# Cross-attention with a routed feed-forward on one core: expert tiles in two stages, the mask added by TensorE, up weights fetched per tile, the shared expert by tanh

## The chip, the cores and the metric

The kernel runs on one core of a Trainium2 chip. The metric is the device time of one execution in microseconds (us). A core has five engines with an instruction stream each: PE (TensorE, matrix products), DVE (VectorE), ACT (ScalarE), POOL (GpSimd) and SP (SyncE, which here only issues DMAs). They meet through semaphores. An engine runs its instructions in the order in which they are written, and a waiting instruction holds up all behind it.

## The reference

Four batches (B) of 512 rows (S) of width 128 (D), a context of 32 rows per batch, 16 heads of width 8, 8 routed experts of hidden width 256 and one shared expert. All is float32.

```python
x = x + xattn(layernorm(x), ctx, ctx, mask)        # scores/sqrt(128) + mask * -1e9, softmax over 32 keys
h = layernorm(x).reshape(-1, 128)                  # 2048 rows
logits = h @ router_w.T + router_b
top_vals, top_idx = top_k(softmax(logits), 2)      # weights normalized over the two
out = sum over the two experts e of weight_e * (silu(h @ w_up[e].T) @ w_down[e].T)
out = out + silu(h @ shared_w_up.T) @ shared_w_down.T
x = x + out
```

## The kernel before, in words

The work on a batch falls into four tiles of 128 rows. A dictionary, TIMES, gives each step of each batch (and tile) a slot number from 0 to 286. Each of PE, DVE, ACT and POOL runs a loop over the slots and emits the steps that are due on it, so that the numbers are an order written out by hand for each engine. The expert stage behind the loop is written as plain loops.

**Attention, per batch b.** DVE takes the statistics of layernorm (`stats`), POOL the inverse root (`rstd`), ACT applies it (`apply`). PE transposes (`xt`), projects q (`q`), and for each tile j multiplies q with a block-diagonal key matrix (`score`, L857): 512 columns, 16 heads of 32 keys, into one of two banks b_score. DVE evacuates with `scalar_tensor_tensor`, which adds the scaled mask (L671), then takes the maximum of each head (L675). POOL subtracts it (`shift`, L387), ACT takes the exponential (`exp`, L474), DVE sums (`rowsum`, L678). PE transposes the probabilities (`pt`, L863), ACT copies them (`ptcopy`), PE multiplies with the values (`pv`, L880), DVE scales by the transposed reciprocal sum (`ot`), PE applies Wo (`wo`), and DVE adds the residual (`x2`, L693) and takes new statistics; POOL again takes the root (`rstd2`, L345 and L346).

**Router.** ACT writes the normalized rows to `xrow`, PE transposes them (`x2t`) and computes eight logits a row (`logit`). DVE picks the two experts (`choose`, L563 to L583), PE counts rows per expert by a prefix product (`prefix`, L766 and L768), DVE turns the counts to places in a buffer with a region for each expert (`places`, L592 to L598; the last writes the row numbers `rowid`). POOL then scatters with indirect DMAs (`sort`, L372), two per tile of rows, eight per batch, 32 in all: each moves 128 rows of 130 floats (the row, its output index and its weight) to `sorted_rows` in HBM. When batch 3 has its places, DVE builds the table (`table`, L602 to L627): for each of 39 tiles of 128 sorted rows its first row and its expert's column in the weights. 39 tiles hold 4,096 row-expert pairs in eight groups that each may end in a partial tile.

**Shared expert.** After all attention: PE multiplies up (L738), ACT takes silu, PE multiplies down to a transposed sum (L748), ACT copies it, PE transposes it back (L758), DVE adds it to x2 (L708).

**Expert stage.** SP waits until all four batches are scattered and the table is there, and then issues one read of 128 rows per tile (L324) into a ring of 16. PE transposes four tiles at a time (L780), DVE copies them (`xst`, L635) and takes the output indices (`ids`, L641). For each pair of tiles PE multiplies up with the rows stationary and the expert's resident columns of `wup` moving (L799), ACT takes silu (L432), PE transposes the hidden rows back (`turn_hidden`, L812), ACT copies (L440), PE multiplies down (L827), DVE weighs the rows (`yrow`, L652), and POOL stores them by indirect DMA, one per tile, 39 in all (L411), into `expert_out`, from a ring of eight row buffers. When all are stored, SP reads them back (L329), DVE adds both experts' rows (L726, L727), and SP writes out.

## Time and profile before

| | us |
|---|---|
| median of 3 runs (lowest to highest) | 190.05 (189.57 to 191.72) |
| the profiled execution, and its span | 190.96, 189.1 |
| busy in the span: PE, DVE, ACT, POOL | 129.1 (68%), 92.3 (49%), 73.6 (39%), 108.6 (57%) |

The span runs from the first to the last instruction of the profiled execution; the device time holds 1.9 us more. All times in rows are us from the span's start, and durations in us unless marked ns. In a timeline a row gives start, duration, engine, line of the kernel, operation, output and input by the program's names, the count, and in brackets the idle time before it with what ended it. An f32 matmul leaves two records. "issue" is time in which an engine waited for nothing that the profile shows.

### The profile page before, as it was taken

Reading aid. Unit: us, or ns where it says so; the run is one execution under the profiler, and the core shown is the slowest. Engines: PE = TensorE matmul, PEld = TensorE weight load, DVE = VectorE, ACT = ScalarE, POOL = GpSimd, SP = SyncE. Lnnn points to the kernel's source line nnn. Section 1 sums busy time; section 2 is a strip of 40 time slices with the busy share of each in tenths; the row PEclk is TensorE's granted clock in tenths of the full one; section 3 lists DMA queues with packets and bytes.
Section 4 is the critical chain, followed back from the end, with each engine's and each line's share of the span. In section 5 each row is a group of like instructions: output and inputs, shape, how many; then the busy total and the mean of one; then the engine's idle time right before and its main releaser. Section 6 shows DMA issues by size and latency. Waiting matters only on the chain.

```text
span 189.1 us, 2634 instructions
## 1 busy us (share of the span) xinstructions
PE 129.1 (68%) x677; PEld 89.7 (47%) x677; DVE 92.3 (49%) x313; ACT 73.6 (39%) x143; POOL 108.6 (57%) x125
## 2 busy tenths in 40 slices
PE   0578999989967591589991005999999999930000
PEld 0423544454627451444430002899999999930000
DVE  0593799998999958287111001123333332120064
ACT  3181488689557443234331000254444444600000
POOL 0595868464443278878777720017787777778200
PEclk9999999999996876559998555599999999996555
DMA  5999400000000010111111105504334331110296
GB/s 178 245 143 295 187 2 0 0 2 3 0 0 0 2 33 28 56 42 56 56 42 56 56 29 112 116 14 109 96 94 109 97 100 45 57 37 29 56 378 232
DMA packets 12862, 15.10 MB, mean 80 GB/s; under 512 B 2208, under 2 KB 9509, under 8 KB 12592
## 3 DMA queue, kind: packets, MB, share of 16 engines
q1 hardware_dynamic: 10144, 10.30, 19.9%
q0 software_dynamic: 2272, 4.24, 6.7%
q10 hardware_dynamic: 432, 0.40, 1.4%
q8 instruction: 6, 0.10, 0.2%
q14 instruction: 8, 0.07, 0.1%
HBM read 9.05 MB, written 6.33 MB: 81 GB/s over the span
## 4 chain that ended last, share of the span: by engine, by line
PE 35%; DVE 22%; issue 15%; POOL 12%; DMA 9%; ACT 3%; SPq 1%; POOLq 1%; ACTq 0%; DVEq 0%
PE b_score L799 10%; POOL sorted_rows L372 9%; PE b_sum L827 5%; PE b_turn L812 5%; PE b_out L827 4%; DVE score L671 4%; DVE rowsum L678 4%; DMA xin<-in_x 3%; PE b_score L857 3%; POOL expert_out L411 2%; DMA yback<-expert_out 2%; DVE stats L529 2%; DVE x L727 1%; PE b_in L780 1%; DVE x L726 1%
## 5 line engine op out<-in xcount | busy, mean ns | idle before, releaser
L411 POOL DMA_INDIRECT expert_out<-yrow,ids x39 | 37.9, 972 | 28.1 <-DVE ids L641 16.7
L372 POOL DMA_INDIRECT sorted_rows<-xrow,rowid x32 | 31.7, 990 | 11.1 <-issue 9.1
L432 ACT ACTIVATE hs<-b_score 128x512 f32<-128x512 f32 (+1 forms) x20 | 11.7, 586 | 44.1 <-PE b_score L799 44.1
L387 POOL TENSOR_TENSOR score<-score,rowmax 128x512 f32<-128x512 f32 x16 | 16.8, 1047 | 11.6 <-DVE rowmax L675 11.4
L799 PE MATMUL b_score<-wup,xst 128*128 x78 | 22.4, 412 | 1.0 <-DVE xst L635 1.0
L857 PE MATMUL b_score<-kblk,qt 128*128 128x512 f32 x32 | 19.1, 698 | 1.3 <-ACT qt L467 1.1
L799 PEld LDWEIGHTS b_score<-wup,xst 128*128 128x128 f32 x78 | 14.6, 210 | 2.6 <-issue 1.3
L780 PE MATMUL b_in<-cst,xs 128*128 128x128 f32 x20 | 4.3, 312 | 14.1 <-DMA xs<-sorted_rows 14.0
L652 DVE TENSOR_TENSOR yrow<-b_sum,xs 128x256 f32<-128x256 f32 x10 | 4.2, 424 | 19.1 <-PE b_sum L827 19.1
L671 DVE SCALAR_TENSOR_TENSOR score<-msk,b_score 128x512 f32<-128x512 f32 x16 | 10.7, 671 | 4.0 <-PE b_score L857 4.0
L812 PE MATMUL b_turn<-cst,hs 128*128 128x128 f32 x78 | 12.3, 280 | 0.0
L440 ACT ACTIVATE hst<-b_turn 128x512 f32<-128x512 f32 (+1 forms) x20 | 11.6, 582 | 0.8 <-PE b_turn L812 0.8
L474 ACT ACTIVATE prob<-score 128x512 f32<-128x512 f32 x16 | 9.9, 625 | 4.1 <-POOL score L387 4.1
L675 DVE TENSOR_REDUCE rowmax<-score 128x16 f32<-128x512 f32 x16 | 11.0, 686 | 0.5
L812 PEld LDWEIGHTS b_turn<-cst,hs 128*128 128x128 f32 x78 | 10.1, 146 | 2.1 <-issue 0.2
L635 DVE COPY xst<-b_in 128x512 f32<-128x512 f32 x5 | 3.5, 692 | 15.3 <-PE b_in L780 15.3
L863 PE MATMUL b_turn<-cst,prob 128*128 128x128 f32 x64 | 10.3, 295 | 0.7 <-ACT prob L474 0.6
L678 DVE TENSOR_REDUCE rowsum<-prob 128x16 f32<-128x512 f32 x16 | 10.3, 677 | 0.8 <-ACT prob L474 0.8
L827 PE MATMUL b_sum<-wdn,hst 128*128 x80 | 10.6, 275 | 0.0
L738 PE MATMUL b_turn<-x2t,wup 128*128 128x512 f32 x16 | 10.5, 772 | 0.0
L652 DVE TENSOR_TENSOR yrow<-b_out,xs 128x256 f32<-128x256 f32 (+1 forms) x10 | 4.1, 411 | 13.1 <-PE b_out L827 13.0
L863 PEld LDWEIGHTS b_turn<-cst,prob 128*128 128x128 f32 x64 | 8.1, 152 | 4.6 <-ACT prob L474 2.4
(119 smaller groups left out, 245.3 us busy)
## 6 DMA issues: line engine op xcount, KB each, us to landing
xs<-sorted_rows SPq DMA_DIRECT2D x39, 65.0 KB, 2.0
yback<-expert_out SPq DMA_DIRECT2D x4, 512.0 KB, 5.0
wup<-in_w_up_t SPq DMA_DIRECT2D x1, 1152.0 KB, 13.1
wdn<-in_w_down_t SPq DMA_DIRECT2D x1, 1152.0 KB, 14.4
xin<-in_x SPq DMA_DIRECT2D x4, 256.0 KB, 7.6
out<-x SPq DMA_DIRECT2D x4, 256.0 KB, 2.2
expert_out<-yrow,ids POOLq DMA_INDIRECT x39, 2.3
sorted_rows<-zeros SPq DMA_DIRECT2D x1, 520.0 KB, 12.4
```

What stands on the lines that cost most here:

```text
L372: nc.gpsimd.indirect_dma_start(out=sorted_rows, out_offset=bass.IndirectOffsetOnAxis(ap=rowid[:, b, c, j:j + 1], axis=0), in_=xrow[:, c, b ...
L387: nc.gpsimd.tensor_tensor(score[:, j], score[:, j], rowmax[:, j].unsqueeze(2).broadcast_to([P, H, CTX]), ALU.subtract).then_inc(shifted_re ...
L411: nc.gpsimd.indirect_dma_start(out=expert_out, out_offset=bass.IndirectOffsetOnAxis(ap=ids[:, t:t + 1], axis=0), in_=yrow[:, t % OUT_RING, ...
L432: nc.scalar.activation(hs[:, p % 2, 0:n], b_score[p % 2][:, 0:n * F].rearrange("s (t f) -> s t f", t=n), ACT.Silu).then_inc(hs_ready, 1)
L440: nc.scalar.activation(hst[:, p % 2, 0:n], b_turn[p % 2][:, 0:n * F].rearrange("f (t c s) -> f t c s", t=n, c=FC), ACT.Copy).then_inc(hst_ ...
L671: nc.vector.scalar_tensor_tensor(score[:, j], msk[:, b, j].unsqueeze(1).broadcast_to([P, H, CTX]), MASK_SCALE, b_score[j % 2][:, :].rearra ...
L678: nc.vector.tensor_reduce(rowsum[:, j], prob[:, j], AX_X, ALU.add).then_inc(rowsum_ready, 1)
L799: ins = nc.tensor.matmul(b_score[p % 2][:, i * F:(i + 1) * F], xst[:, g % 2, k], routed_up[:, bass.ds(cols[k], F)], start=True, stop=True)
L812: ins = nc.tensor.transpose(b_turn[p % 2][:, k * P:(k + 1) * P], hs[:, p % 2, i, c * P:(c + 1) * P], ident)
L827: ins = nc.tensor.matmul(dst, hst[:, p % 2, i, c], routed_down[:, bass.ds(cols[t % GROUP] + c * D, D)], start=c == 0, stop=c == FC - 1)
L857: nc.tensor.matmul(b_score[j % 2][:, :], qt[:, t], kblk[:, b], start=True, stop=True).then_inc(s_done, 1)
L863: ins = nc.tensor.transpose(b_turn[j % 2][:, g * P:(g + 1) * P], prob[:, j, g * GH:(g + 1) * GH].rearrange("p h k -> p (h k)"), ident)
```

## The change

- **Two stages of expert tiles.** The first 16 tiles (FIRST_TILES) are whole tiles of batches 0 to 2; SP reads them when three batches are scattered. A first table with 16 entries is made after batch 2's places, a second with 23 entries after batch 3's; what the first took of each expert is kept in `used`.
- **One order for all.** TIMES now has 435 slots and also orders the expert stage on all engines (`turn`, `xst`, `up`, `hid`, `down`, `weigh_rows`, `yout`), and the shared expert of a batch stands among the attention of later batches.
- **Mask on PE.** The mask is transposed once on PE (`mask_turn`), split by ACT and DVE in two parts of type float32r (`mask_hi`, `mask_lo`), and added in the score's bank by two matmuls of 32 rows with a tiled identity (`eye`) ahead of the score matmul. DVE takes the maximum straight from the bank and also does the subtraction; POOL's `shift` is gone.
- **Up weights.** Only the shared expert's are resident. For each tile SP reads 256 columns (128 KB) of `w_up_t` into a ring of eight (`wsel`); they are the stationary operand, the rows move, and the hidden rows come out transposed. `turn_hidden` and its copy are gone.
- **Shared expert.** silu as 0.5 v (1 + tanh(v/2)): ACT takes tanh (`half`), DVE multiplies (`silu`), down gives untransposed rows, DVE adds them with the factor 0.5. One bank, `b_share`, is used for both steps.

```diff
@@ TIMES, two of its lines @@
-    sort=[[210, 225, 258, 283], [220, 238, 269, 284], [235, 246, 273, 285], [251, 261, 279, 286]],
+    sort=[[141, 153, 165, 175], [194, 204, 216, 222], [231, 239, 243, 249], [277, 284, 292, 306]],
...
+    yout=[297, 312, 319, 327, 335, 343, 349, 356, 365, 375, 384, 393, 400, 409, 416, 423, 429, 432, 433, 434],
@@ SP @@
-            for b in range(B):
+            for b in range(B - 1):
                 sp.wait_ge(rows_sorted[b], 16 * TOPK * NT)
             sp.wait_ge(table_ready, 1)
             for g in range(GROUPS):
                 of = tiles_of(g)
+                if of[0] == FIRST_TILES:
+                    sp.wait_ge(rows_sorted[B - 1], 16 * TOPK * NT)
+                    sp.wait_ge(table_ready, 2)
...
+                for t, row_at, col_at in zip(of, rows, cols):
                     if t >= IN_RING:
                         sp.wait_ge(yrow_ready, (t - IN_RING) // 2 + 1)
+                    sp.dma_start(xs[:, t % IN_RING, :], sorted_rows[bass.ds(row_at, P), :]).then_inc(xs_loaded[t % IN_RING], 16)
+                    if t >= W_RING:
+                        sp.wait_ge(h_done, (t - W_RING) // 2 + 1)
+                    sp.dma_start(wsel[:, t % W_RING, :], routed_up[:, bass.ds(col_at, F)]).then_inc(w_loaded[t % W_RING], 16)
@@ POOL @@
-                    for j in range(NT):
-                        if due(slot, "shift", b, j):
-                            pool.wait_ge(max_ready, NT * b + j + 1)
-                            nc.gpsimd.tensor_tensor(score[:, j], score[:, j], rowmax[:, j].unsqueeze(2).broadcast_to([P, H, CTX]),
-                                                    ALU.subtract).then_inc(shifted_ready, 1)
...
+                for p in range(PAIRS):
+                    if due(slot, "yout", p):
+                        store_rows(p)
@@ ACT @@
+                            nc.scalar.activation(half[:, c], b_share[:, :], ACT.Tanh, scale=0.5).then_inc(half_ready, 1)
@@ DVE @@
-                            nc.vector.scalar_tensor_tensor(score[:, j], msk[:, b, j].unsqueeze(1).broadcast_to([P, H, CTX]), MASK_SCALE,
-                                                           b_score[j % 2][:, :].rearrange("p (h k) -> p h k", h=H),
-                                                           ALU.mult, ALU.add).then_inc(score_evac, 1)
-                            dve.wait_ge(score_evac, NT * b + j + 1)
-                            nc.vector.tensor_reduce(rowmax[:, j], score[:, j], AX_X, ALU.max).then_inc(max_ready, 1)
+                            scores = b_score[j % 2][:, :].rearrange("p (h k) -> p h k", h=H)
+                            own(nc.vector.tensor_reduce(rowmax[:, j], scores, AX_X, ALU.max))
+                            nc.vector.tensor_tensor(score[:, j], scores, rowmax[:, j].unsqueeze(2).broadcast_to([P, H, CTX]),
+                                                    ALU.subtract).then_inc(shifted_ready, 1)
...
+                            nc.vector.scalar_tensor_tensor(silu[:, c], half[:, c], 1.0, b_share[:, :],
+                                                           ALU.add, ALU.mult).then_inc(silu_ready, 1)
@@ PE @@
-                            nc.tensor.matmul(b_score[j % 2][:, :], qt[:, t], kblk[:, b], start=True, stop=True).then_inc(s_done, 1)
+                            nc.tensor.matmul(b_score[j % 2][:, :], mask_hi[k, b], eye[k, :], start=True, stop=False)
+                            nc.tensor.matmul(b_score[j % 2][:, :], mask_lo[k, b], eye[k, :], start=False, stop=False)
+                            nc.tensor.matmul(b_score[j % 2][:, :], qt[:, t], kblk[:, b], start=False, stop=True).then_inc(s_done, 1)
...
+                    pe.wait_ge(w_loaded[t % W_RING], 16 * rounds(t, W_RING))
+                    for c in range(FC):
+                        k = FC * i + c
+                        ins = nc.tensor.matmul(b_score[p % 2][:, k * P:(k + 1) * P], wsel[:, t % W_RING, c * P:(c + 1) * P],
+                                               xst[:, g % 2, t % GROUP], start=True, stop=True)
```

**Where instructions move.** POOL's stream before, its end from batch 2's variance on (`xrow` is the copy for the second expert):

```order
L345 TENSOR_SCALAR vareps<-mv 128x4
L346 TENSOR_TENSOR rstd<-vareps,minus_half 128x4
L372 DMA sorted_rows<-xrow,rowid 16512x130 x2
L399 COPY xrow<-xrow 128x4x128
L372 DMA sorted_rows<-xrow,rowid 16512x130 x2
L345 TENSOR_SCALAR vareps<-mv 128x4
L346 TENSOR_TENSOR rstd<-vareps,minus_half 128x4
L372 DMA sorted_rows<-xrow,rowid 16512x130 x2
L399 COPY xrow<-xrow 128x4x128
L372 DMA sorted_rows<-xrow,rowid 16512x130 x26
L411 DMA expert_out<-yrow,ids 4096x128 x39
```

and POOL's stream now, from batch 2's variance on:

```order
L379 TENSOR_SCALAR vareps<-mv 128x4
L380 TENSOR_TENSOR rstd<-vareps,minus_half 128x4
L412 DMA sorted_rows<-xrow,rowid 16512x130 x2
L443 COPY xrow<-xrow 128x4x128
L412 DMA sorted_rows<-xrow,rowid 16512x130 x14
L379 TENSOR_SCALAR vareps<-mv 128x4
L380 TENSOR_TENSOR rstd<-vareps,minus_half 128x4
L443 COPY xrow<-xrow 128x4x128
L412 DMA sorted_rows<-xrow,rowid 16512x130 x6
L421 DMA expert_out<-yrow,ids 4096x128 x2
L412 DMA sorted_rows<-xrow,rowid 16512x130 x2
L421 DMA expert_out<-yrow,ids 4096x128 x37
```

Batch 3's variance and copy have moved behind all 24 scatters of batches 0 to 2, and the first two stores stand ahead of its last two scatters.

DVE's stream before, from batch 0's choice of experts to its row numbers (`score` and `rowmax` are batch 3's evacuations):

```order
L576 TENSOR_TENSOR hot<-cst,topi 128x32 x2
L583 TENSOR_TENSOR hots<-hot 128x32
L671 SCALAR_TENSOR_TENSOR score<-msk,b_score0 128x512
L675 TENSOR_REDUCE rowmax<-score 128x16
L671 SCALAR_TENSOR_TENSOR score<-msk,b_score1 128x512
L675 TENSOR_REDUCE rowmax<-score 128x16
L689 TENSOR_TENSOR ot<-b_out,rsumt 128x512
L536 SCALAR_TENSOR_TENSOR shift<-mv,rstd 128x4
L592 TENSOR_TENSOR place<-b_row,taken 128x32
```

and now, where the evacuations behind it are the third and fourth of batch 2:

```order
L606 TENSOR_TENSOR hot<-cst,topi 128x32 x2
L613 TENSOR_TENSOR hots<-hot 128x32
L740 TENSOR_TENSOR x2<-b_out,xb 128x512
L559 BN_STATS stats<-x2 128x6 x4
L562 BN_AGGR mv<-stats 128x2 x4
L622 TENSOR_TENSOR place<-b_row,taken 128x32
L625 TENSOR_TENSOR placed<-hot,place 128x32 x2
L626 TENSOR_TENSOR taken<-taken,b_row 128x8
L627 TENSOR_REDUCE row_of<-placed 128x8
L628 CAST rowid<-row_of 128x8
L617 TENSOR_SCALAR xrow<-tanh 128x4
L618 TENSOR_SCALAR xrow<-tanh 128x4
```

Batch 0's router has moved ahead of six of the sixteen evacuations, and its weights are written directly behind its row numbers.

DVE's stream now, around the start of the expert stage (batch 3's row numbers, the first group's copy, and the first and last step of the second table):

```order
L628 CAST rowid<-row_of 128x8
L684 COPY xst<-b_in 128x512
L690 SCALAR_TENSOR_TENSOR ids<-xs,outside 128x4
L637 TENSOR_TENSOR count<-taken,srt 128x8
...
L676 TENSOR_TENSOR outside<-early,late_rows 128x23
L701 TENSOR_TENSOR yrow<-b_turn0,xs 128x256
```

The second table, 28 instructions, stands between the first group's copy and the first weighting of expert rows.

## Rows read from the trace of the kernel before

**Rows 1.** The page, the chain that ended last: its shares by engine

```profile
PE 35%; DVE 22%; issue 15%; POOL 12%; DMA 9%; ACT 3%; SPq 1%; POOLq 1%; ACTq 0%; DVEq 0%
```

**Rows 2.** The page, granted TensorE clock in 40 slices, 9 is 90% or more

```profile
PEclk9999999999996876559998555599999999996555
```

**Rows 3.** Timeline of POOL: start, duration in us, line, operation, [idle before]

```profile
66.87 1.24 POOL L372 DMA_INDIRECT sorted_rows<-xrow,rowid  x1 [1.99 <-DVE xrow L588]
...
72.44 0.29 POOL L345 TENSOR_SCALAR vareps<-mv 128x4 f32<-128x4 f32 x1
...
81.08 0.97 POOL L372 DMA_INDIRECT sorted_rows<-xrow,rowid  x1 [0.30 <-issue]
...
109.32 0.97 POOL L372 DMA_INDIRECT sorted_rows<-xrow,rowid  x1 [0.30 <-issue]
...
126.73 0.97 POOL L411 DMA_INDIRECT expert_out<-yrow,ids  x1 [16.44 <-DVE ids L641]
...
175.30 0.97 POOL L411 DMA_INDIRECT expert_out<-yrow,ids  x1 [0.30 <-issue]
```

**Rows 4.** Timeline of DVE, 17 to 89 us, columns as above

```profile
17.25 0.69 DVE L671 SCALAR_TENSOR_TENSOR score<-msk,b_score 128x512 f32<-128x512 f32 x1 [2.78 <-PE b_score L857]
...
23.23 0.68 DVE L671 SCALAR_TENSOR_TENSOR score<-msk,b_score 128x512 f32<-128x512 f32 x1
23.94 0.69 DVE L675 TENSOR_REDUCE rowmax<-score 128x16 f32<-128x512 f32 x1
24.54 0.68 DVE L678 TENSOR_REDUCE rowsum<-prob 128x16 f32<-128x512 f32 x1
...
52.08 0.18 DVE L563 TENSOR_TENSOR logit<-b_row,rows_s 128x32 f32<-128x32 f32 x1
...
54.33 0.68 DVE L671 SCALAR_TENSOR_TENSOR score<-msk,b_score 128x512 f32<-128x512 f32 x1
...
58.11 0.18 DVE L592 TENSOR_TENSOR place<-b_row,taken 128x32 f32<-128x32 f32 x1
...
59.06 2.46 DVE L678 TENSOR_REDUCE rowsum<-prob 128x16 f32<-128x512 f32 x4
...
61.44 0.68 DVE L693 TENSOR_TENSOR x<-b_out,xb 128x512 f32<-128x512 f32 x1
...
63.35 0.52 DVE L683 RECIPROCAL rsum<-rowsum 128x64 f32<-128x64 f32 x1
...
82.16 0.17 DVE L598 CAST rowid<-row_of 128x8 uint32<-128x8 f32 x1
...
88.33 0.20 DVE L627 TENSOR_TENSOR outside<-early,late 128x39 uint32<-128x39 f32 x1
```

**Rows 5.** Busy us (and count) of PE, PEld, DVE, ACT, POOL; clock; DMA

```profile
20.00:66.00 46.00, 39.01 (x204) 23.02 (x203) 42.93 (x126) 32.69 (x66) 25.17 (x31) 0.96 0.03 12
```

**Rows 6.** The chain that ended last, in order of time: start, us, what

```profile
9.90 1.64 PE b_in L841 x4
...
144.80 0.44 PE b_in L780 x4
...
145.23 0.87 PE b_score L799 x4
...
146.54 0.89 PE b_out L827 x8
```

**Rows 7.** Groups by shape: xcount, busy us, mean ns of one

```profile
L857 PE MATMUL b_score<-kblk,qt 128*128 128x512 f32 x32 | 19.1, 698 | 1.3 <-ACT qt L467 1.1 <-DVE score L671 0.2
...
L768 PE MATMUL b_row<-hots,ones 128*128 128x32 bf16 x4 | 0.8, 190 | 0.0
```

**Rows 8.** SP's timeline from 112 us; then DMA issues, KB, us to landing

```profile
112.48 9.24 SPq L324 DMA_DIRECT2D xs<-sorted_rows  x16
...
xs<-sorted_rows SPq DMA_DIRECT2D x39, 65.0 KB, 2.0
...
wup<-in_w_up_t SPq DMA_DIRECT2D x1, 1152.0 KB, 13.1
```

More of the change, by code:

```diff
@@ L102 @@
[L102 to L112 removed]
+    stats=[0, 6, 14, 22],
@@ L259, in xattn_moe @@
         xs_loaded = [sem(f"xs_loaded{i}") for i in range(IN_RING)]
+        w_loaded = [sem(f"w_loaded{i}") for i in range(W_RING)]
         y_stored = [sem(f"y_stored{i}") for i in range(OUT_RING)]
```

500 lines of the change are left out of this document (262 added, 238 removed).

## The prediction

> **What bounds the kernel now.** I first read the page's busy shares (the table above): no engine is busy for nearly the whole span, so none bounds it by its sum, and the bound has to be found by stage. The chain that ended last [rows 1] mixes PE, DVE and POOL. So the third view is POOL's timeline [rows 3]. POOL issues 71 indirect DMAs, 32 that scatter rows into `sorted_rows` and 39 that store expert rows. The scatters run from 66.87 to 110.3; the 10th starts at 81.08 and the 32nd at 109.32, 1.28 us apart (28.24 over 22). The stores run from 126.73 to 175.30, 48.57 over 38 steps, 1.278 each. Both trains are as dense as POOL can issue. Before the first, POOL waits for the router. Between them it stands idle for 16.4 us, because no tile is read until all four batches are scattered and PE, DVE and ACT must carry the first pair through. After the last store started come 13.8 us (189.1 - 175.3) of landing, reading back, adding and writing out. So the end is: time of the first scatter, 71 issues of 1.28, the holes in POOL's train, and 13.8.
>
> What precedes the first scatter is attention. DVE's rows [rows 4] and the window 20 to 66 us [rows 5] show DVE busy for 42.9 of 46 us, PE for 39.0: DVE sets the pace there and PE has 15% spare.
>
> **The change on POOL.** The 16 subtractions of the row maximum leave POOL; they had no place in either train and buy nothing there. What is moved is worth more: the scatters of batch 0 stand right behind its own router, while DVE still works on batches 2 and 3; the first stores stand among batch 3's scatters. The sum is therefore made from when each batch's places are known.
>
> **When attention starts.** The first evacuation was at 17.25 [rows 4]. Scores now wait for the mask: four transposes behind the value blocks and ahead of batch 0's own transposes, at the 1.64 us that four take there [rows 6], then a copy and a DVE step that lie beside the q projection, then two mask matmuls. I add 1.64 + 1.3 for what the transposes push in ACT's queue + 0.8 for the first tile's mask at the slow early rate: 21.0.
>
> **DVE up to batch 2's places.** An evacuation was 0.71 (23.23 to 23.94) + 0.60 (23.94 to 24.54) [rows 4]. The new pair, maximum then subtraction, has the same dependence and size: 1.31. DVE's new order has, up to batch 2's row numbers, all 16 evacuations (20.96), 16 row sums of 0.60 (9.6), three choices of 2.25 (52.08 to 54.33, 6.75), three x2 with statistics of 1.91 (61.44 to 63.35, 5.7), three places of 0.95 (58.11 to 59.06, 2.85), three output scalings of 0.6 (1.8), three reciprocals (1.3), and of the shared expert four silu products and one addition at 0.6 (3.0), small ones 0.8. Sum 52.8. DVE idled 6.7% in [rows 5]; at that rate it is 56.6.
>
> **PE beside it.** In those 56.6 us PE has its 39.0 [rows 5], and of the shared expert two batches and one step: each batch two 512-column matmuls of 0.86 and 16 records of 0.11, 3.5, together 6.9. The mask matmuls are not in the trace. An f32 score matmul leaves two records (32 for 16), on average 0.70 each [rows 7]; a bf16 one leaves one record, 0.19 for 32 columns [rows 7]. Bounds of one mask matmul: 0.2 (below a bf16 record of any shape it can't be) and 1.40 (two f32 records at the mean). I take 0.21, a quarter of the 0.86 of a warm f32 one, because the operands are declared in the rounded format, which I expect to leave one record: 15 tiles x 0.43 = 6.4. PE is then 52.3 of 56.6, 92%. Nothing hides much on either engine any more, so I take 58 us: batch 2's places at 79. At the upper price PE needs 81 us or more (a rival below).
>
> **Scatters and the latency of batch 3.** Batch 2's eight scatters run 79.2 to 89.4. Batch 0's and 1's are long done (52 to 63, 66 to 77). In POOL's new order batch 3's variance root stands behind batch 2's last scatter, so the whole latency from there to batch 3's row numbers is bare: before it was 72.44 (root) to 82.33 (row numbers) = 9.9 us [rows 3, 4]. It gives 89.4 + 9.9 + 0.6 for one silu product now in DVE's way: 99.9. This 10 us hole replaces the old one of 16.4.
>
> **The first store.** Tiles 0 to 15 are read once 24 scatters have landed: last start 88.1, landed 90.4, SP's reads. SP issued 16 row reads in 9.24 [rows 8], 0.58 each; now two per tile, 8 for the first group: 95.7, landed 97.7 at 2.0 each [rows 8]. That is before 99.9, hidden. But the group's copy stands behind batch 3's places on DVE, and then the whole second table, which I price as the old one, 82.33 to 88.53, 6.2 us [rows 4], ahead of the first weighting: 99.9 + 0.85 + 6.2 + 0.42 = 107.4. POOL meanwhile issues six of batch 3's scatters, 99.9 to 107.6. No hole.
>
> **The rest.** From 99.9 POOL has 8 + 39 = 47 issues: the last starts at 99.9 + 46 x 1.278 = 158.7. PE feeds it if a pair costs under 2.56. Up 0.87, down 0.89, half a group of transposes 0.22 [rows 6]: 1.98, and the hidden transposes (0.44) with their copy are gone; those savings lie behind POOL and are worth nothing in themselves. The up weights were resident and are now 39 reads of 128 KB, through SP. SP needs 2 x 0.58 = 1.16, with its second table read some 1.2, per tile, against 1.278: covered, barely, and with eight weight buffers a read may take some 8 us before it is felt.
>
> **Sum.** 158.7 + 13.8 = 172.5 span. Before, the profiled execution was 190.96 for 189.1, and the median 190.05: 172.5 + 1.9 - 0.9 = **173.5 us**.
>
> **Rules weighed.** DVE was at work between 82.33 and 88.53, and the scatters next to it keep 1.28 [rows 3, 4]. The Trainium skill, "SBUF — State Buffer", section "Who interferes with whom", says the two share a port pair, and a VectorE operation in a two-port mode keeps POOL from writing the descriptors of its DMAs. It speaks against laying scatters beside attention; what it would do is rival B. Of the clock, the slices stand at 5 where PE was partly idle (before and after the scatters' end) and at 9 in the dense expert stage [rows 2]. The skill's "TensorE: Matmul & The Clock Gate", section "What's actually happening", has the clock fall to 1.2 GHz after idleness; PE will be idle for a fifth of the expert stage; that is rival E.
>
> **Rivals.**
> A. Attention or batch 3's chain comes later than I lay it: PE at 92% and a hole of 10 us with eight engine changes. For it: in-order engines near their limit; against it: the idle shares of [rows 5]. Eight us more: 182. Chance 0.15.
> B. Each scatter on the path waits for a DVE operation of 0.69: eight of batch 2, 5.5 us: 179. Against it: the steady 1.28. 0.07.
> C. Weight reads come late. If each took the 13.1 us of the large load at the start [rows 8], eight buffers give one tile per 1.9 us: 39 from 92 is 166, a last store at 172, 187 in all. Against: 2.0 for a row read of half the size. 0.05.
> D. Slower than before: a mask matmul costs like f32. PE then has 18 + 43 + 5 of waits + 28 times its price up to batch 2's places. At 1.40 that is 105 instead of 79: 199.5. It passes the old time from a price of about 1.1 us. For it: the shape is the score matmul's and 28 of them add up; against: the format. 0.06.
> E. The clock halves in the expert stage and stays: a pair costs 3.96, 20 pairs from 99.5 end at 179, in all about 194. Against: a PE at half clock is never idle, which is the state in which the slices show 9 [rows 2]. 0.03.
> That the first stage is not filled is no case: 24 scatters hold at least 16 whole tiles for any routing.
>
> **How the numbers follow.** My forecast has 0.64, its own range 167 to 180 (attention without stalls, 52.8, gives 168; PE-bound waits add 6). With A, B and part of C the range is 166 to 185. The measurement tells about 1%, 188.1 to 191.9. Faster: 0.64 + 0.15 + 0.07 + 0.04 = 0.90; within: 0.03; slower: 0.07.
>
> **What would show it.** Mask matmuls with one record near 0.21; the first scatter near 52; batch 2's last scatter near 88; a hole of about 10 us before batch 3's, and none after; stores 1.278 apart until about 158.7, none started by a wait for DVE; 13.8 behind them. Wrong would be: holes in the stores that end with DVE (C or E), mask records of 0.4 or more, or batch 3's first scatter later than 108.

## The result, and the profile after

The changed kernel takes 178.6 us, the median of four runs (177.26 to 182.21), against 190.28 for the kernel before beside it: a ratio of 0.935, 95% interval 0.925 to 0.946. It is faster, as predicted, but by 11.7 us where 16.5 were forecast; 178.6 lies inside the range of 166 to 185. The ratio leaves out the longest of the four runs (182.21), which is over 1.5% above the shortest. The profiled execution took 177.6 us for a span of 175.8.

The page of the kernel after, busy time and granted clock in 40 slices:

```profile
PE 128.5 (73%) x745; PEld 91.6 (52%) x745; DVE 101.0 (57%) x343; ACT 62.3 (35%) x120; POOL 92.5 (53%) x111
...
PEclk9999999999999999999996569699999999995555
```

Its chain that ended last, shares by engine, to be held against [rows 1]:

```profile
PE 54%; DMA 11%; DVE 10%; issue 9%; POOL 6%; ACT 4%; SPq 3%; POOLq 1%; ACTq 0%
```

PE's share has gone from 35% to 54% and DVE's from 22% to 10%. That is the first sign of what the prediction had wrong: it put DVE in front during attention. Between 20 and 55 us the chain now runs over PE (25 us, DVE 2.6), where before it ran over DVE (22 us).

POOL's timeline after (start, duration in us, line, operation, [idle before]), the rows that answer to [rows 3]: the first scatter of batches 0, 1 and 2, then batch 3's root, its first scatter, the first store and the last:

```profile
55.74 1.24 POOL L412 DMA_INDIRECT sorted_rows<-xrow,rowid  x1 [0.67 <-issue]
...
70.59 1.10 POOL L412 DMA_INDIRECT sorted_rows<-xrow,rowid  x1 [0.69 <-issue]
...
81.44 0.97 POOL L412 DMA_INDIRECT sorted_rows<-xrow,rowid  x1 [0.30 <-issue]
...
91.37 0.26 POOL L379 TENSOR_SCALAR vareps<-mv 128x4 f32<-128x4 f32 x1
...
102.97 1.12 POOL L412 DMA_INDIRECT sorted_rows<-xrow,rowid  x1 [7.59 <-DVE rowid L628]
...
110.78 0.97 POOL L421 DMA_INDIRECT expert_out<-yrow,ids  x1 [0.30 <-issue]
...
161.84 0.97 POOL L421 DMA_INDIRECT expert_out<-yrow,ids  x1 [0.30 <-issue]
```

The old hole of 16.4 us before the first store is gone; one of 11.6 us stands between batch 3's root and its first scatter (with the root, a copy and 7.59 us of waiting in it), and from 102.97 on POOL issues without a hole: 58.87 us to the last store, 1.28 apart. Behind that store come 13.96 us.

DVE's timeline after: batch 1's and batch 3's row numbers, the second table's first and last operation, the first product:

```profile
69.23 0.17 DVE L628 CAST rowid<-row_of 128x8 uint32<-128x8 f32 x1
...
101.98 0.17 DVE L628 CAST rowid<-row_of 128x8 uint32<-128x8 f32 x1
...
102.73 0.16 DVE L637 TENSOR_TENSOR count<-taken,srt 128x8 f32<-128x8 f32 x1
...
108.80 0.18 DVE L676 TENSOR_TENSOR outside<-early,late_rows 128x23 uint32<-128x23 f32 x1
109.02 0.42 DVE L701 TENSOR_TENSOR yrow<-b_turn,xs 128x256 f32<-128x256 f32 x1
```

The table took 6.25 us; the first product stands right behind it and is finished 1.3 us ahead of its store.

Windows after (busy us and count of PE, PEld, DVE, ACT, POOL; granted clock; DMA share; GB/s): early attention, the stretch up to batch 1's places, that up to batch 2's, batch 3's chain:

```profile
20.40:54.60 34.20, 33.07 (x156) 17.95 (x155) 28.45 (x79) 21.73 (x43) 4.16 (x7) 1.00 0.00 1
54.60:69.40 14.80, 14.80 (x84) 9.06 (x83) 13.69 (x52) 8.84 (x18) 9.94 (x12) 1.00 0.12 38
69.40:79.80 10.40, 9.82 (x64) 6.48 (x63) 9.88 (x39) 6.16 (x13) 8.01 (x9) 1.00 0.12 39
...
91.40:103.00 11.60, 8.14 (x25) 4.54 (x26) 4.43 (x31) 2.93 (x7) 1.92 (x4) 0.60 0.50 126
```

In the first 34 us PE is busy for 33.07 and DVE for 28.45. Beside [rows 5] (DVE 42.93 and PE 39.01 of 46) the two have changed places. Over the first three windows together, 59.4 us, PE is busy for 57.7 and DVE for 52.0.

### The profile page after: what moved, and what is told of

Its sections match the earlier page's. It is cut to its first block, busy times and chain, and to the rows that moved or that the text cites. A ratio compares the mean times of both kernels' runs of the same rounds, so it can differ in the third digit from the quotient of the medians.

```text
span 175.8 us, 2822 instructions
## 1 busy us (share of the span) xinstructions
PE 128.5 (73%) x745; PEld 91.6 (52%) x745; DVE 101.0 (57%) x343; ACT 62.3 (35%) x120; POOL 92.5 (53%) x111
## 4 chain that ended last, share of the span: by engine, by line
PE 54%; DMA 11%; DVE 10%; issue 9%; POOL 6%; ACT 4%; SPq 3%; POOLq 1%; ACTq 0%
PE b_score L900 10%; PE b_turn L864 8%; PE b_score L851 8%; PE b_score L898 4%; POOL sorted_rows L412 4%; DMA xin<-in_x 4%; DMA xs<-sorted_rows 3%; PE b_share L801 3%; PE b_turn L908 3%; PE b_in L829 3%; PE b_score L899 2%; PE b_in L883 2%; DMA yback<-expert_out 2%; PE b_share L808 2%; PE b_row L944 2%
## 5 line engine op out<-in xcount | busy, mean ns | idle before, releaser
L473 ACT ACTIVATE hid<-b_score 128x512 f32<-128x512 f32 (+1 forms) x20 | 11.5, 586 | 37.5 <-PE b_score L851 37.5
L851 PE MATMUL b_score<-xst,wsel 128*128 128x128 f32 x156 | 21.2, 291 | 3.0 <-issue 3.0
L851 PEld LDWEIGHTS b_score<-xst,wsel 128*128 128x128 f32 x156 | 19.9, 205 | 4.4 <-issue 4.4
L864 PE MATMUL b_turn<-wdn,hid 128*128 x156 | 21.4, 284 | 0.4 <-ACT hid L473 0.3
L864 PEld LDWEIGHTS b_turn<-wdn,hid 128*128 128x128 f32 x156 | 19.0, 194 | 1.4 <-issue 0.8
L720 DVE TENSOR_REDUCE rowmax<-b_score 128x16 f32<-128x512 f32 x16 | 11.0, 689 | 8.6 <-PE b_score L900 8.4
L801 PE MATMUL b_share<-x2t,wup 128*128 128x512 f32 x16 | 10.4, 737 | 2.8 <-DVE silu L758 2.2
L528 ACT ACTIVATE probt<-b_turn 128x512 f32<-128x512 f32 x16 | 9.3, 594 | 6.6 <-PE b_turn L908 6.6
L721 DVE TENSOR_TENSOR score<-b_score,rowmax 128x512 f32<-128x512 f32 x16 | 11.1, 692 | 0.5
L543 ACT ACTIVATE half<-b_share 128x512 f32<-128x512 f32 x8 | 4.8, 594 | 14.8 <-PE b_share L801 14.7
L898 PE MATMUL b_score<-eye,mask_hi 32*128 32x512 f32 x16 | 8.5, 530 | 1.8 <-ACT qt L504 1.8
## 6 DMA issues: line engine op xcount, KB each, us to landing
wdn<-in_w_down_t SPq DMA_DIRECT2D x1, 1152.0 KB, 11.6
```

Of the source, the lines that this page charges most:

```text
L473: nc.scalar.activation(hid[:, p % 2, 0:n], b_score[p % 2][:, 0:n * F].rearrange("f (t c s) -> f t c s", t=n, c=FC), ACT.Silu).then_inc(hid ...
L720: own(nc.vector.tensor_reduce(rowmax[:, j], scores, AX_X, ALU.max))
L721: nc.vector.tensor_tensor(score[:, j], scores, rowmax[:, j].unsqueeze(2).broadcast_to([P, H, CTX]), ALU.subtract).then_inc(shifted_ready, 1)
L801: nc.tensor.matmul(b_share[:, :], wup[:, c * P:(c + 1) * P], x2t[:, b], start=True, stop=True).then_inc(up_done, 1)
L851: ins = nc.tensor.matmul(b_score[p % 2][:, k * P:(k + 1) * P], wsel[:, t % W_RING, c * P:(c + 1) * P], xst[:, g % 2, t % GROUP], start=Tru ...
L864: ins = nc.tensor.matmul(b_turn[p % 2][:, i * D:(i + 1) * D], hid[:, p % 2, i, c], routed_down[:, bass.ds(cols[t] + c * D, D)], start=c == ...
```

## The experiments

Every "after" below is the change's profile above. Where a total is noisy (the reason comes with **prewarm**) the verdict goes by distances inside a profile.

**one_stage.** SP reads no tile before all four batches are scattered and both tables are there; the last tile's scatters go ahead of all stores, and the second table a little earlier. Both tables are still built:

```diff
-            for b in range(B - 1):
+            for b in range(B):
                 sp.wait_ge(rows_sorted[b], 16 * TOPK * NT)
-            sp.wait_ge(table_ready, 1)
+            sp.wait_ge(table_ready, 2)
-    sort=[..., [277, 284, 292, 306]],
-    table=[234, 279],
+    sort=[..., [277, 284, 292, 296]],
+    table=[234, 275],
```

> This kernel keeps the mask on PE, the weights as stationary operand and the rest of the change, but goes back to one stage: the table of all 32 tiles is read once, after the rows of all four batches are sorted, so POOL issues all 32 scatters before its first store. My theory, that the two stages are worth what they hide: in the profile after, POOL's last scatter starts at 114.6 and the table's chain to the first store took some 14 us in the kernel before, so the first store starts near 127.5 and 31 more at 1.28 us each put the last one near 167.5; with the tail of 14 us the span is 181 to 182, some 6 us above the 175.8 of the profile after. If the 16 places of the scatters and stores that stay interleaved were the whole gain (16 x 1.28 = 20 us less a hole of 16 us), the same figure of 4 to 6 us results. Rival, that the gain came from the rows being ready earlier and the stages only move issues about: a span within 1.5 us of 175.8.

Measured: 199.7 us, span 197.9, 22 us above after and slower than the kernel before. My expectation counted 32 stores where there are 39; the seven are 9 us of the 16 by which it was short. POOL's timeline of one_stage:

```profile
104.93 1.12 POOL L412 DMA_INDIRECT sorted_rows<-xrow,rowid  x1 [7.59 <-DVE rowid L628]
...
130.42 0.97 POOL L421 DMA_INDIRECT expert_out<-yrow,ids  x1 [15.43 <-DVE ids L690]
...
143.00 0.97 POOL L421 DMA_INDIRECT expert_out<-yrow,ids  x1 [2.68 <-DVE yrow L701]
...
182.12 0.97 POOL L421 DMA_INDIRECT expert_out<-yrow,ids  x1 [0.30 <-issue]
```

The last store starts 20.3 us later than after: 2.0 for a later batch 3, 15.1 for the hole that is back, 3.2 for two waits between stores. The stages are the change's gain and more. The rest of it, in this order of steps, loses: beside [rows 3] the last scatter starts at 114.01 instead of 109.32, though the first starts 9 us earlier (57.69 against 66.87). A train that begins early but has batch 3's latency in its middle ends later than one that begins late and runs through.

**no_mask_matmul.** Leaves the mask out of the scores:

```diff
-    nc.tensor.matmul(b_score[j % 2][:, :], mask_hi[k, b], eye[k, :], start=True, stop=False)
-    nc.tensor.matmul(b_score[j % 2][:, :], mask_lo[k, b], eye[k, :], start=False, stop=False)
-    nc.tensor.matmul(b_score[j % 2][:, :], qt[:, t], kblk[:, b], start=False, stop=True)...
+    nc.tensor.matmul(b_score[j % 2][:, :], qt[:, t], kblk[:, b], start=True, stop=True)...
```

> This kernel leaves the mask out of the scores: the two mask matmuls of each of the 16 score tiles are not issued. My theory, that PE was the engine that held the early attention back, at .65 us a tile for the mask: 16 x .65 = 10.4 us less work on PE, the places of batch 1 some 4 us earlier than the 69.2 of the profile after, POOL's train to batch 3's root ends 2 us earlier, batch 3's first scatter at 99.5 to 101 instead of 103.0, and the span 172.5 to 174. Rival, that VectorE bounds the attention (as the prediction had it): only the first tile's share goes, the first scatter stays within 1.2 us of 103.0, and the span is 174.6 to 175.8.

Measured: span 170.6. Batch 1's row numbers came at 63.78 (69.23 after), batch 3's first scatter at 97.49 (102.97), the last store at 156.37 (161.84): 5.5 us earlier all the way through, more than the 2 to 4 expected, and far beyond the 1.2 of a kernel that waits for VectorE. The first evacuation came only 1.2 us earlier (19.22). So PE was the bound of early attention. Not all of the 5.5 us need be the mask's: PE's slow start (last section) ended inside the second score here (19.83 to 21.4) and at 22.3 after, and root_early, where it ended by 20.8, ran 0.8 us ahead of after at batch 0's and 1's scatters with the same work. Some 1 us is my estimate from that pair. The window of no_mask_matmul from its first evacuation to 50 us:

```profile
19.20:50.00 30.80, 27.46 (x137) 15.15 (x136) 28.22 (x80) 22.10 (x44) 5.52 (x10) 1.00 0.01 1
```

Without the mask DVE is just in front again (28.22 against 27.46). The size of the term is in after's chain, in order of time (start, us, what):

```profile
31.15 0.42 PE b_score L898
31.57 0.23 PE b_score L899
31.80 1.05 PE b_score L900 x2
```

The two mask matmuls take 0.65 us of PE's time a tile at full pace, not the 0.43 of the prediction. They do leave one record each, as assumed, but not near 0.21: their means of 530 and 416 ns (next fence) are more than their share of the chain, since each record reaches into the next one.

Groups of the kernel after, by shape:

```profile
L898 PE MATMUL b_score<-eye,mask_hi 32*128 32x512 f32 x16 | 8.5, 530 | 1.8 <-ACT qt L504 1.8
L899 PE MATMUL b_score<-eye,mask_lo 32*128 32x512 f32 x16 | 6.7, 416 | 0.0
```

**root_early.** Batch 3's root goes ahead of batch 2's last two scatters in POOL's order:

```diff
-    sort=[..., [231, 239, 243, 249], ...],
+    sort=[..., [231, 239, 243, 252], ...],
```

> The last two scatters of batch 2 are put behind the root of batch 3 in POOL's order (sort slot of its last tile 249 to 252), and nothing else. In the profile after, the root stood at 91.37, right behind batch 2's last scatter. My theory, that POOL's train of scatters holds batch 3's chain: the root starts 2 x 1.28 = 2.5 us earlier, at 88.9, batch 3's first scatter at 100.5 instead of 103.0, and every store of the end 2.3 to 2.5 us earlier, since the two scatters fit in the idle time before batch 3's copy: span 173.4, a ratio to the kernel before of .92 against .935. Rival, that batch 3's chain waits for VectorE or PE by then, or that the tables and weight reads of the first group come too late for earlier stores: less than .7 us.

Measured: ratio 0.9225 (0.9163 to 0.9287), median 176.56, profiled span 173.6. POOL's timeline of root_early:

```profile
88.23 0.23 POOL L379 TENSOR_SCALAR vareps<-mv 128x4 f32<-128x4 f32 x1 [0.25 <-DVE mv L562]
...
99.63 0.99 POOL L412 DMA_INDIRECT sorted_rows<-xrow,rowid  x1 [6.84 <-DVE rowid L628]
...
108.73 0.97 POOL L421 DMA_INDIRECT expert_out<-yrow,ids  x1 [1.72 <-DVE yrow L701]
...
159.80 0.97 POOL L421 DMA_INDIRECT expert_out<-yrow,ids  x1 [0.30 <-issue]
```

The root comes 3.1 us earlier, batch 3's first scatter 3.3, the last store 2.0: 1.3 us goes into a new wait, for the first product. 0.8 us of each is not the edit's: the first scatters of batches 0, 1 and 2 (54.93, 69.79, 80.62) already stand 0.8 ahead of after, from an earlier end of the slow start. That leaves 2.3 us at the root, where the row now ends with a wait for DVE's statistics, and 1.2 at the last store. POOL's train did hold batch 3's chain, by those 2.3 us; by the totals the gain is not shown, as the interval overlaps the change's (0.9246 to 0.9461).

**no_shared.** Leaves the shared expert out (its projections, half, silu and sum):

```diff
-    if due(slot, "half", b, c):
+    if False:
```

and the same for silu, share_up, share_down and res.

> This kernel leaves the shared expert out. My theory, that the shared expert's up projection, half and silu of the last batch stand in the chain from batch 3's root to its row numbers (10.8 us in the profile after, of which 4.3 us from the logits to the row numbers) and that the rest of it loads PE and VectorE early: batch 3's first scatter 3 to 4 us earlier than 103.0, and the span 171.8 to 173. Rival, that the chain is set by the routing's own steps and the shared expert fits in its gaps: within 1 us of 175.8.

Measured: 179.65 us, span 177.7: longer than after although work is gone. Its early scores ran at the slow pace until 30.8, batch 0's first scatter at 59.96 against 55.74, so the total says nothing of the shared expert. From batch 3's root (94.43) to its first scatter (105.07) it has 10.64 us against 11.60. The shared expert costs that chain 1 us, not 3 to 4. By that distance the rival is nearer: most of its work there fits into the routing's gaps.

**prewarm.** Nine matmuls of operands already at hand in PE's idle time ahead of the first scores, into a bank not yet used:

```diff
                 if due(slot, "mask_turn", 0):
+                    for _ in range(7):
+                        nc.tensor.matmul(b_out[:, 0:P], wk_s[:, :], ctxrep[:, 0]..., start=True, stop=True)
```

and one each ahead of batch 0's q and its first score.

> Nine matmuls of 128x128 whose result nobody reads are put into PE's idle stretches ahead of the first scores: seven between batch 0's values and the mask transposes (8.1 to 11.7 in the profile after), one ahead of batch 0's q and one ahead of its first score. Why: in the profiles so far the first scores run at half the later pace (2.08 us against 1.12 for the same matmul), and the moment at which they speed up differs from run to run: at 22.3 in the profile after, 26 in one_stage, 30.8 in no_shared, 20.2 in the kernel before, all of them alike up to there; batch 0's places came at 54.4, 56.4 and 58.6 in step with it. My theory, that PE's slow start is part of what the attention costs and most of the spread between runs: the speed-up comes before 18, the first evacuation at 18.5 to 20.4, batch 0's places 1 to 3 us earlier than 54.4, the span 173 to 175.5 and a smaller spread. Rival, that the moment does not depend on what PE did before: it stays spread between 20 and 31, and the ratio to the kernel before stays within .93 to .94.

Measured: median 174.53, ratio 0.9118 (0.9081 to 0.9155), which does not overlap the change's 0.9246 to 0.9461: 4 us for nine useless matmuls. Six of its seven runs lie within 173.2 to 175.4. The seventh, the profiled one, took 180.3 and shows why; its granted clock and its PE timeline:

```profile
PEclk9998556999999999999879558999999999997555
```

```profile
11.63 0.63 PE L971 MATMUL b_share<-cst,msk 128*128 128x128 f32 x4 [1.43 <-DVE vblk L587]
...
16.02 0.70 PE L902 MATMUL b_score<-eye,mask_hi 32*128 32x512 f32 x1 [1.24 <-ACT qt L504]
...
25.95 2.08 PE L904 MATMUL b_score<-kblk,qt 128*128 128x512 f32 x2
```

PE had reached the fast pace before 11.6 (four transposes in 0.63, where after took 1.09), then waited twice (0.52 and 1.24 us) and fell back to the slow one, which is 1.2 GHz by the 5 of the clock's slices, until 29.9. two_steps has the same nine matmuls and the same two waits and kept the pace; it had waited 0.42 us ahead of the transposes, this execution 1.43. What decides stays open. The theory fits six runs by their times, though only the seventh was profiled; that nine matmuls are enough to keep the pace in every execution is not so.

**pe_pad8.** Eight extra transposes a pair from the third on:

```diff
+                for k in range(8):
+                    nc.tensor.transpose(b_row[:, (k % 4) * P:(k % 4 + 1) * P], ident, ident)
                 for i, t in enumerate(pair_of(p)):
```

> Eight extra 128x128 transposes of a constant, whose result nobody reads, run on PE ahead of the up projection of every pair from the third on. By the rows of the profile after (4 x 128 columns .49 to .60 us warm) they cost .9 to 1.0 us a pair, so PE's work per pair goes from some 2.0 to 2.9 us, over the 2.56 us of POOL's two stores. My theory, that POOL's stores set the pace of the expert stage with a PE cover of .5 us a pair: PE falls .35 to .45 us behind on each of 18 pairs, 6 to 8 us, less the margin of 1.3 to 4 us that the profile after has: span 178 to 182. Rival, that PE sets the pace already: 18 x .95 = 17 us more, 193. Rival, that the tables and weight reads on SP set it: under 1 us.

Measured: span 180.1. From batch 3's first scatter (102.20) to the last store (165.80) are 63.6 us against 58.87: 4.7 more. The stores now wait for the product, 1.84, 1.29 and three times 0.97 us, as here:

```profile
134.52 0.97 POOL L421 DMA_INDIRECT expert_out<-yrow,ids  x1 [1.84 <-DVE yrow L701]
```

The expected span holds. PE, now without a pause, takes 5.77 us for two pairs (transposes of the rows at 133.13, 138.90, 144.66); less 0.88 for each eight extra ones that is 2.01 a pair. After's PE had the room the prediction gave it (1.98 a pair against 2.56).

**w_twice.** Each tile's up weights are read a second time, into a buffer of its own:

```diff
                     sp.dma_start(wsel[:, t % W_RING, :], routed_up[...]).then_inc(w_loaded[t % W_RING], 16)
+                    sp.dma_start(wsel2[:, t % W_RING, :], routed_up[...]).then_inc(w_loaded[t % W_RING], 16)
...
-                    pe.wait_ge(w_loaded[t % W_RING], 16 * rounds(t, W_RING))
+                    pe.wait_ge(w_loaded[t % W_RING], 32 * rounds(t, W_RING))
```

> Each expert tile's up weights are read twice, into two buffers of which one is used. SP's DMA issues stand .515 us apart in the profile after, and a tile costs SP 1.17 us with its share of the table reads. My theory, that POOL's 1.28 us a tile covers SP's 1.17 with .11 to spare: with a third issue a tile costs SP 1.69 us, .41 more than POOL's pace, so from the point at which SP's lead is used up (it may run 8 tiles ahead) the stores come 1.69 apart: 39 x 1.69 = 66 us from SP's first tile at 93.9 puts its last issue at 159.8, and the last store some 6 us later at 166: 4 us later than 161.8, span 178 to 181. Rival, that the weight reads are already the bound: 39 x .515 = 20 us, span 195. Rival, that they are hidden entirely: 175.8 within .5.

Measured: span 188.4. The last store stands 72.1 us behind batch 3's first scatter (102.30 to 174.41), 13.2 more than after, where I had 4. SP's pace was 1.80 us a tile (122.17 for the 17th row read, 161.67 for the 39th), near the 1.69 assumed. What I had wrong is how late a store follows its read: 174.41 - 161.67 = 12.7 us here, where I put 6. After has 147.67 to 161.84, 14.2. There each pair's product behind the first is done 2.2 to 5.9 us ahead of its store, and a store that has waited for its product starts 0.8 us behind it: the feed's lead is some 1.4 to 5.1 us, not the eight tiles that the ring of eight suggests. "Covered, barely" was right for the pace and too easy for the depth. Part of the delay is the clock's: after waits of 2.6 and 2.0 us for rows PE worked at about half pace, which the granted clock shows as well (0.81 from 140 to 150 us, 0.79 from 160 to 170). PE's timeline of w_twice, a group of up records after such a wait and one without:

```profile
137.75 0.47 PE L830 MATMUL b_in<-cst,xs 128*128 128x128 f32 x1 [2.58 <-DMA xs<-sorted_rows]
...
139.82 3.62 PE L852 MATMUL b_score<-xst,wsel 128*128 128x128 f32 x16
...
145.81 2.02 PE L852 MATMUL b_score<-xst,wsel 128*128 128x128 f32 x16
```

**shift_on_pool.** DVE copies, POOL subtracts, as before; the mask stays on PE:

```diff
-    own(nc.vector.tensor_reduce(rowmax[:, j], scores, AX_X, ALU.max))
-    nc.vector.tensor_tensor(score[:, j], scores, rowmax[:, j]..., ALU.subtract).then_inc(shifted_ready, 1)
+    nc.vector.tensor_copy(score[:, j], scores).then_inc(score_evac, 1)
+    dve.wait_ge(score_evac, NT * b + j + 1)
+    nc.vector.tensor_reduce(rowmax[:, j], score[:, j], AX_X, ALU.max).then_inc(max_ready, 1)
...
+    nc.gpsimd.tensor_tensor(score[:, j], score[:, j], rowmax[:, j]..., ALU.subtract).then_inc(shifted_ready, 1)
```

> The evacuation of the scores goes back to the way of before: VectorE copies the scores from PSUM and finds the maximum in SBUF, and POOL subtracts it (1.05 us for each of 16 tiles, 16.8 us in all); the mask stays on PE and everything else stays. VectorE does a copy instead of a subtraction, which costs about the same. My theory, that what the mask on PE brings is POOL's time between its scatters: two subtractions a tile's wait stand in front of scatters from 55 to 91, at least 8 of the 16 fall there, 8 us on a train that already bounds batch 3's root at 91.4: batch 3's first scatter 3 to 8 us later than 103.0, span 179 to 184. Rival, that POOL has that time free where it falls (it idles 20 to 55 in the profile after) : within 1.5 us of 175.8.

Measured: span 183.8; batch 3's first scatter at 111.26 and the last store at 170.15, both 8.3 us later than after. Batch 0's first scatter is 1.8 us later, batch 1's 5.2, batch 2's 8.3. The expected span holds, the shift is at the edge of what was expected. Once scatters stand beside attention, freeing POOL of the subtractions is worth 8 us. The prediction put it at nothing in the order of before; no run tests that.

**filler.** Idle-time matmuls in batch 3's chain:

```diff
+                if slot in (241, 250):
...
+                    for _ in range(2 if slot == 241 else 4):
+                        nc.tensor.matmul(b_in[:, :], wq_s[:, :], xnt[:, :], start=True, stop=True)
```

> Six matmuls of 128x512 whose result nobody reads (1.0 us each at full clock, from the q projection's rows) are put into PE's waits of batch 3's chain: two in the wait for the shared expert's silu (82.3 to 84.6 in the profile after), four behind the shared expert's down projection (89.2 to 93.7). Why: in the profile after the clock's slice from 87.9 on shows .6 and .5, and the transposes, logits and shared up projection of the chain take 1.54, 1.87 and 2.06 us against .60, .96 and 1.13 at full clock. My theory, that PE's idle time brings the clock down and the chain pays for it: the three run at .6, .96 and 1.1, and the time from batch 3's root on POOL (91.37) to its first scatter (102.97) falls from 11.6 to 9.2 to 10.3 us. Rival, that the clock falls anyway (whatever PE does there): 11.6 or, if the fillers stand in the way, up to .6 more. The whole time is of less use here, since the early attention differs by 1 to 3 us from run to run; the length of that chain tells.

Measured: root at 93.11, first scatter at 104.47: 11.36 us against 11.60. Windows of filler across the chain:

```profile
91.00:94.40 3.40, 3.38 (x8) 1.14 (x6) 0.68 (x1) 0.00 (x0) 2.99 (x4) 1.00 0.18 59
94.40:97.00 2.60, 1.28 (x4) 0.56 (x4) 0.16 (x1) 1.79 (x5) 0.59 (x2) 1.00 0.10 23
97.00:100.00 3.00, 2.49 (x9) 2.12 (x10) 0.60 (x6) 0.46 (x1) 0.11 (x1) 0.61 0.68 183
```

The rival won. PE was busy up to 94.4 and the clock stayed at 1.00 until about 97, then fell all the same, about where the logits start (97.51). The transposes took 1.39 us at full clock, so their 1.54 after is mostly their wait for the activations one by one, not the clock.

**table_late.** root_early, with the second table behind the second pair's product:

```diff
-    table=[234, 279],
+    table=[234, 313],
```

> To root_early is added that VectorE builds the table of the second stage behind the second pair's product (slot 279 to 313) instead of ahead of the first pair's. In root_early that table took 101.19 to 107.5, the first pair's product came right behind it at 107.52, and POOL's first store waited 1.72 us for it (108.73). My theory, that the table is now the next wait: the first product comes at 103 to 104, the first store follows the scatters without a wait (7 issues behind batch 3's first scatter, 9.0 us instead of 9.1 + 1.4), the last store starts 46 x 1.277 = 58.7 us behind batch 3's first scatter (60.17 in root_early), 1.4 us less. Rival, that SP then gets the second stage's table too late (it asked for tile 17 at 117 in root_early, the table would be ready near 112) and a store of the second stage waits for its tile: 60 us or more, no gain.

Measured: the rival. The first product came at 107.35 (107.52 in root_early), since PE's pair was only then ready, and the last store 61.87 us behind batch 3's first scatter instead of 60.17. One store waited 2.31 us: the table was finished at 118.9, and SP stood from 113.5 to 119.0. Of that the late table costs 1.9 us, for in root_early SP went on at 117.1, its table done at 107.5. The table only looked like the wait; PE's row behind it was as late.

**best.** root_early, table_late, prewarm, two fillers at each place, and batch 3's first shared up projection, half and silu moved behind its row numbers:

```diff
-    share_up=[..., [262, 274]],
+    share_up=[..., [271, 274]],
```

> All that the runs so far point to, together: batch 3's root ahead of batch 2's last two scatters (root_early), the second table behind the second product (table_late), PE kept busy ahead of the first scores (prewarm) and in the waits of batch 3's chain (two dummies at each of the two places of filler), and the shared expert's first up projection, half and silu of batch 3 moved behind its row numbers. My theory: root_early measured .9225 of the kernel before and prewarm .9118 where the change alone had .9354; the two work on different stretches (POOL's order at 91, PE's pace at 15 to 30), .013 and .024 add up to .899; the table 1.4 us, the chain 1 to 2.5 us more: .88 to .89, 168 to 170 us. Rival, that they share one gain (an earlier batch 3 runs into SP's and PE's supply of the first tiles): .905 or more.

Measured: ratio 0.9128 (0.9078 to 0.9179). Batch 3's first scatter was the earliest of all (95.06), but the last store came 64.64 us behind it, with waits of 2.54 and 3.99 us for products. (This profile took 176.4 us; the six executions lie between 173.6 and 177.2.)

**two_steps.** root_early's and prewarm's edits alone.

> root_early and prewarm alone, without the three edits that best had besides: batch 3's root ahead of batch 2's last two scatters, and nine idle-time matmuls ahead of the first scores. best came to .9128, no better than prewarm's .9118: its first product was ready at 103.8 and its first store waited 2.54 us, and one of the second stage 3.99 us behind the table moved late. My theory, that these two moves are sound and the late table spoiled best: both move batch 3's first scatter, neither lengthens what follows, and the last store starts 60.2 us behind that scatter as in root_early (64.6 in best); ratio .895 to .905, 171 to 173.5 us. Rival, that an earlier batch 3 only waits longer for the first product, whatever else is done: .910 to .915, and 61.5 us or more between the two.

Measured: ratio 0.9079 (0.9042 to 0.9116), median 173.58: above 0.905, below 0.910. POOL's timeline of two_steps:

```profile
96.76 0.99 POOL L412 DMA_INDIRECT sorted_rows<-xrow,rowid  x1 [6.84 <-DVE rowid L628]
...
105.74 0.97 POOL L421 DMA_INDIRECT expert_out<-yrow,ids  x1 [1.48 <-DVE yrow L701]
...
156.97 0.97 POOL L421 DMA_INDIRECT expert_out<-yrow,ids  x1 [0.30 <-issue]
```

The 60.2 us behind batch 3's first scatter are as expected. This is the fastest version measured, 5 us under the change; against prewarm alone the intervals overlap (0.9042 to 0.9116, 0.9081 to 0.9155), so root_early's share in it is not shown by the totals.

## Why the prediction was right and wrong

The gain was overstated, its cause was right. The two stages take the hole of 16.4 us away (one_stage: 20 us without them), the subtractions have to be off POOL for it (shift_on_pool: 8 us), and from batch 3's first scatter on the count of 47 issues at 1.278 is exact: 58.8 forecast, 58.87 measured.

- **When attention starts.** 21.0 forecast, 20.42 measured. Right in the sum; in the terms it is partly luck: the four transposes took 1.09, not 1.64, the first tile's mask 1.15 (17.16 to 18.31), not 0.8.
- **DVE up to batch 2's places / PE beside it.** This step failed. PE was forecast at 92% with DVE in front; until 54.6 PE was in front (33.07 busy of 34.2) and DVE waited. The forecast had the two almost level (busy 52.8 and 52.3 us); up to batch 2's places DVE's sum came true (52.0) and PE's did not (57.7). The mis-sized term is the mask matmul: 0.21 each, 0.65 a tile measured instead of 0.43, 3.3 us over 15 tiles; the slow pace until 22.3 adds some 0.9 (half of the 1.85 us from 20.4), and the rest is not split up. no_mask_matmul shows the whole price of the mask at the end as 5.5 us, or some 4.5 without its earlier fast pace. Batch 0 and 1 were scattered from 55.74 and 70.59 where 52 and 66 were forecast, two times for which the prediction shows no working.
- **Batch 2's scatters.** Forecast from its own places at 79 to 89.4. The places came at 79.6, right by chance of sums, but the scatters began at 81.44 and ended at 91.35: they queued behind batch 1's, late by the step above. I had that train "long done". 2.0 us.
- **Latency of batch 3.** 10.5 us forecast from root to first scatter, 11.6 measured: 10.8 to the row numbers and 0.8 more, to 102.97, before POOL's DMA starts, which the step left out. Its clock was 0.60. Together with the 2.0 this is the 3.1 us at that scatter (99.9 to 102.97).
- **The first store.** The second table was priced right (6.2, measured 6.25). The first product was done at 109.44 where 107.4 was forecast, still ahead of its store: hidden, as said.
- **The rest.** PE has its room (pe_pad8), SP its pace with a lead of a few us (w_twice). The tail is 13.96 (13.8).
- **Sum.** Of the 5.1 us between 173.5 and 178.6, 3.3 are in the span (172.5 forecast, 175.8 measured) and 1.8 around it: the median was put 0.9 under the profiled execution and came 1.0 above.
- **The signs.** The mask's records came at 0.53 and 0.42 us, over the 0.4 that was named as a sign of being wrong. The first scatter came 3.7 us late, batch 2's last at 90.38 instead of 88, the hole was 11.6 instead of 10. The stores kept 1.28, and none waited for DVE, as said.

The rivals. A has its half truth: attention and batch 3's chain came 3 us later, not 8, since nothing else stalled. B, scatters held up by DVE: with DVE busy for 13.69 of 14.8 us the scatters from 59.05 on kept 1.28. The Trainium skill's "SBUF — State Buffer", section "Who interferes with whom", has DVE block POOL in its two-port modes, which it gives to copies, casts and `tensor_scalar`, not to reductions or `tensor_tensor`. DVE's time there is mostly reductions and operations on two tensors, so that these rows hardly test it. C: row and weight reads landed after 2.7 us, not 13.1. D: the mask matmul's price is far below the 1.1 of the turning point. E: from 114 on the clock's slices stand at 9 in the expert stage. Once, at 110, the clock fell for one group (0.65 from 110 to 113 us; 16 up records took 3.09 us, at 126.80 they took 2.02). PE had waited 2.12 us before it, and no store waited for it; w_twice shows the same in the middle of the stage. PE's timeline after:

```profile
110.14 3.09 PE L851 MATMUL b_score<-xst,wsel 128*128 128x128 f32 x16 [2.12 <-issue]
```

Where it fell for longer, in batch 3's chain, PE had idled 4.5 us (89.2 to 93.7); by the Trainium skill's "TensorE: Matmul & The Clock Gate", section "What's actually happening", that idleness is the cause. filler took most of that idle time away; counted from batch 3's root the fall came some 2 us later (2.4 us behind the root after, 4.5 in filler), but came. What else brings it about stays open.

Also open: what the shared expert costs early on (no_shared's start was too slow to tell), and why two_steps gained less than the sum of its parts.

## What to carry to other kernels

When a schedule is cut into stages, ask first what stands between the end of one train and the start of the next: the hole of 16 us decided here, and with it back the same edits took 9 us more than the kernel before (one_stage). Price an operation that the trace lacks by engine time per tile and set it against the neighbour's room: with PE and DVE forecast level, 0.22 us too little on each of 15 tiles was enough to put PE in front. A move that wins on the first scatter is only worth what the feed behind it can follow: of 6.2 us gained there in two_steps 4.9 arrived.

## What the hardware showed that was not expected

**The slow start.** The same first scores ran at half pace (2.08 us for a 512-column f32 matmul of two records, 1.12 later), and the moment of the change differed between executions of kernels that are alike up to there: 20.8 in root_early, 22.3 after, 26 in one_stage, 30.8 in no_shared. PE's timeline after:

```profile
18.31 2.08 PE L900 MATMUL b_score<-kblk,qt 128*128 128x512 f32 x2
...
22.25 1.12 PE L900 MATMUL b_score<-kblk,qt 128*128 128x512 f32 x2
```

and that of one_stage:

```profile
22.31 2.08 PE L900 MATMUL b_score<-kblk,qt 128*128 128x512 f32 x2
...
26.76 1.13 PE L900 MATMUL b_score<-kblk,qt 128*128 128x512 f32 x2
```

Batch 0's row numbers followed it (54.4, 56.4, 58.6), and every store behind them. The clock's slices stand at 9 there in both, so this start is only seen in the durations of the matmuls; in prewarm's profile the same 2.08 us stand beside slices of 5. The 2 us by which one_stage's batch 0 was later than after's are this start alone; such a difference is to be taken off before an edit is credited. Work in PE's idle time ahead of the scores had it at the fast pace before the mask transposes in two_steps (11.34, four in 0.63 us) and took 4 us off the median in prewarm.

**Waking POOL.** From the end of DVE's row numbers (102.15) to POOL's first scatter of batch 3 are 0.8 us, in the change and in every kernel made from it; a chain that ends in a DMA of POOL has to count it.
